# A four-layer graph network on one core: another order of group A's work in rounds 4 to 6

### Which function is being tuned?

```python
x = layernorm(x + sage(x, W, b, src, dst))            # [x, mean of neighbours] @ W + b
x = layernorm(x + lightgcn(edge_index, x))            # 3 sums over neighbours, averaged with x
x = layernorm(x + gcn(x, W1, b1, W2, b2, W3, b3))     # 3 GCN layers with self loops, then propagation
x = layernorm(x + tensor_product(x, edge_attr, edge_weight, ...))
# every layer gathers x[src] and sums over edges with one dst:
sums = segment_sum(x[src] * norm, dst, n)
```

### Which lines change?

On VectorE the scan of A moves ahead of `u_rows(A)` (the residual and the last norm's statistics of A). On PE `x_to_cols(B)` and `edge_out(A)` come ahead of `sage(A)`, and `gcn2(A)` comes behind `edge_in(B)`. On ScalarE `z_rows(A)` (the copy of SAGE's result) moves behind `edge_1(A)`. All of it holds for rounds 4 to 6 only; what is computed is the same.

```diff
 # PE
                 gcn3(B)
                 x2_to_cols(B)
+                if r >= 4:
+                    x_to_cols(B)
+                    edge_out(A)
+                    sage(A)
+                    gcn1(B)
+                    edge_in(B)
+                    gcn2(A)
+                    sage(B)
+                    gcn2(B)
+                    edge_out(B)
+                    return
                 sage(A)
                 x_to_cols(B)
                 edge_out(A)
 # ScalarE
                 x2_cols(B)
-                z_rows(A)
+                if r < 4:
+                    z_rows(A)
                 x_cols(B)
                 u_root(A)
                 edge_1(A)
+                if r >= 4:
+                    z_rows(A)
                 late(part.before(), 1)
 # VectorE
+                scan_first = r in (4, 5, 6)
+                if scan_first:
+                    scan(A)
                 u_rows(A)
-                scan(A)
+                if not scan_first:
+                    scan(A)
```

### Where does the old version spend its time?

The page is one execution under the profiler, slowest core; times in us unless marked ns, Lnnn a source line. Parts: engine busy times, 40 slices in busy tenths (PEclk is TensorE's granted clock), DMA queues, the critical chain, the costliest instruction groups (busy, mean ns, idle before and its releaser), DMA issues.

```text
span 4046.3 us, 77158 instructions
## 1 busy us (share of the span) xinstructions
PE 2845.2 (70%) x16252; PEld 2234.0 (55%) x16252; DVE 3068.2 (76%) x10181; ACT 2032.7 (50%) x5121; POOL 2197.7 (54%) x2217
## 2 busy tenths in 40 slices
PE   4997888788888888432488888888756523366665
PEld 4995666656665665222267666667555322244443
DVE  6888878859997998677678885888533588677766
ACT  0005777767776777211277776777522455311111
POOL 1007777745553554555445543545477565477776
PEclk8558999999998999555599998999877555587777
DMA  4334667676666665999755554555455566433332
GB/s 91 90 81 131 190 188 194 190 174 152 149 149 121 149 147 140 167 175 174 161 151 160 163 150 135 160 164 160 129 153 154 128 159 151 126 99 96 98 98 78
DMA packets 786721, 579.24 MB, mean 143 GB/s; under 512 B 88045, under 2 KB 701261, under 8 KB 786556
## 3 DMA queue, kind: packets, MB, share of 16 engines
q1 hardware_dynamic: 716236, 435.85, 38.4%
q0 software_dynamic: 70400, 142.50, 19.0%
HBM read 336.17 MB, written 243.66 MB: 143 GB/s over the span
## 4 chain that ended last, share of the span: by engine, by line
DVE 29%; POOL 21%; issue 18%; PE 13%; ACT 9%; DMA 4%; SPq 3%; DVEq 1%; ACTq 1%; POOLq 0%
POOL g_src L590 12%; DVE run L1486 6%; POOL g_dst L590 5%; POOL out_dram L644 5%; DMA loc<-table 3%; DVE z_st L1435 3%; DVE u_st L1435 3%; DVE v_sb L1530 3%; DVE v_sb L1527 3%; SPq L301 2%; PE ps_h L700 2%; PE ps_e L700 2%; ACT x_out L985 2%; PE ps_e L754 2%; PE ps_h L677 1%
## 5 line engine op out<-in xcount | busy, mean ns | idle before, releaser
L590 POOL DMA_INDIRECT g_src<-table,index_slot_or_local x1000 | 980.1, 980 | 816.5 <-PE ps_e L666 418.9
L590 POOL DMA_INDIRECT g_src<-table,index_slot_or_zero x600 | 595.9, 993 | 548.2 <-PE ps_e L666 307.1
L1486 DVE TENSOR_TENSOR_SCAN run<-mask,run,ps_e 128x500 f32<-128x500 f32 (+1 forms) x275 | 344.4, 1253 | 172.9 <-PE ps_e L666 136.2
L985 ACT ACTIVATE x_out<-v_sb,u_nb,u_rs 125x128 f32<-125x128 f32 x1000 | 411.2, 494 | 0.0
L590 POOL DMA_INDIRECT g_src<-in_x_dram,index_src x200 | 215.3, 1076 | 347.5 <-PE ps_xT L666 259.8
L671 PE MATMUL ps_r<-ident,run 128*125 128x128 f32 x600 | 127.8, 346 | 374.0 <-DVE run L1486 371.8
L671 PEld LDWEIGHTS ps_r<-ident,run 128*125 128x125 f32 x600 | 97.7, 232 | 437.0 <-DVE run L1486 326.4
L808 PE MATMUL ps_h<-x2T,w_gcn 128*128 128x500 f32 x500 | 263.6, 609 | 61.6 <-ACT x2T L985 46.3
L666 PE MATMUL ps_e<-ident,g_src 125*128 125x125 f32 x1300 | 228.7, 306 | 109.4 <-DMA g_src<-table,index_slot_or_local 94.6
L985 ACT ACTIVATE e_out<-ps_e,col_dv 125x128 f32<-125x128 f32 x500 | 142.5, 368 | 313.1 <-PE ps_e L756 313.1
L677 PEld LDWEIGHTS ps_h<-w_gcn,h2T 128*125 128x125 f32 x2000 | 259.9, 193 | 71.0 <-issue 66.0
(11 more groups left out here) (279 smaller groups left out, 7472.9 us busy)
## 6 DMA issues: line engine op xcount, KB each, us to landing
table<-e_out SPq DMA_DIRECT2D x400, 224.0 KB
g_dst<-table SPq DMA_DIRECT2D x300, 224.0 KB
x_in<-in_x_dram SPq DMA_DIRECT2D x200, 224.0 KB
out_dram<-x_out SPq DMA_DIRECT2D x200, 224.0 KB
table<-loc SPq DMA_DIRECT2D x150, 224.0 KB
loc<-table SPq DMA_DIRECT2D x150, 224.0 KB
g_src<-table,index_slot_or_local POOLq DMA_INDIRECT x1000
work<-in_dst_ext_dram SPq DMA_DIRECT2D x50, 250.5 KB
```

Source lines behind the costliest of these rows:

```text
L590: pool.indirect_dma_start(out=dst[:, j, :], out_offset=None, in_=src, in_offset=bass.IndirectOffsetOnAxis(ap=index[:, j:j + 1], axis=0)).t ...
L985: return nc.scalar.activation(out_, in_, func, bias=bias, scale=scale)
L1486: v.tensor_tensor_scan(run[b][:, :], mask[:, bass.ds(g * C, C)], xT[b][:, :] if r == 0 else ps[e_bank(r, b)][:, 0:C], run[1 - b][:, C - 1: ...
```

### What were the times without the change?

| | before |
|---|---|
| median of 3 runs | 4046.61 us (4046.59 to 4055.05) |
| profiled execution, its own time | 4048.09 us |
| span of its profile | 4046.3 us |
| VectorE busy | 3068.2 us (76%) |
| PE (matmul) busy | 2845.2 us (70%) |
| PE weight load busy | 2234.0 us (55%) |
| GpSimd busy | 2197.7 us (54%) |
| ScalarE busy | 2032.7 us (50%) |
| DMA, mean | 143 GB/s |

### Faster or slower?

Run time went down by 0.69%.

| | before | changed |
|---|---|---|
| median | 4046.6 us (4037.93 to 4055.05, 6 runs) | 4017.88 us (4013.37 to 4030.42, 6 runs) |
| ratio | | 0.9931, 95% interval 0.9912 to 0.9949 |
| profiled execution, its own time | 4048.09 us | 4013.37 us |
| span of its profile | 4046.3 us | 4011.6 us |

The changed kernel was 28.7 us faster in these runs, outside the range of 4026 to 4064 us.

The account below looks back on a forecast made before the run. The prediction took a ring through VectorE, PE and ScalarE, not one engine, to set each pair's period. About 0 per pair plus 2 us lost at three round starts gave 4048 us, range 4026 to 4064 us.

Parts of the forecast that it names:

- the stages between the rounds: Radial-weight stages on PE between rounds: the forecast gave them no term in its sum.
- The ring: Pairs of rounds 4 and 5: VectorE from z_rs to xdT of B, 12.26 us, then PE and ScalarE, 3.59 us.
- Sum per pair: about 0: Pairs of rounds 4 and 5: scan(A) starts 2.9 us earlier, but u_rows(A) is only moved, so no net gain.
- A loss of 0.6 us at each of three round starts: Round starts: VectorE waits for ps_e instead of h3, an estimated 0.6 us each, together 2 us.
- The strongest way to the other side: All 50 pairs: earlier edges of A free z_sd of B, the 1.2 us wait goes, 60 us saved, time 3987 us.
- The slower way: Pairs: ScalarE's delay exceeds its 1.4 us of slack ahead of e_out; 0.4 us per pair costs 20 us.

### Why was the prediction wrong?

The step that failed is the one that left the stages between the rounds out of the sum. In them PE computes radial weights; the prediction put their change at nothing without a reason, and they hold 29.9 of the 34.7 us by which the spans of the two profiled executions differ. The main cause of the measured 28.7 us is their TensorE clock: behind rounds 4, 5 and 6 the kernel before was granted 0.56, 0.72 and 0.55 of the full clock, the changed one 0.84, 0.83 and 0.95. What the new order gains in its own stretch is 7.3 us: 48 steps from pair to pair in rounds 4 and 5 took 15.72 us in place of 15.87 us.

That these stages go by the clock and not by the kernel is shown by a second profile of each. Behind round 4 the kernel before took 50.8 us at 0.56 in one execution and 39.8 us at 0.85 in the other, the changed kernel 40.2 us at 0.84 and 49.5 us at 0.58. With extra matmuls that kept PE busier there, the clock was 0.90 or more in both kernels, the stages behind rounds 4 to 6 were equally long to within 0.7 us, and the two lay 4.8 us apart (4035.23 and 4030.44 us). Run once more beside each other without any addition, they lay 9.9 us apart (4035.5 and 4025.57 us; ratio 0.9978, 0.9956 to 0.9999), 7.0 us by the means. So most of the 28.7 us did not come again.

What sets the level of the clock stays open. Behind round 4 each kernel showed both levels. Behind round 6 all six profiles without extra matmuls went with the order on PE and ScalarE: 0.55, 0.56 and 0.55 (35.0, 34.9 and 34.6 us) with the old order, which the kernel with only VectorE's order changed also has, and 0.95, 0.94 and 0.93 (22.6, 23.0 and 24.1 us) with the new one. All engines run the same program in both kernels in the last 23 pairs of that round, and PE pauses for 2.5 us at the start of the stage in all six, so no reason for it is seen; six profiles don't exclude chance. If the new order gave these 12 us in every execution, the kernels would lie some 18 us apart (7.3 + 12 - 1.5 us, the last for the longer round 6). Side by side they lay 7.0 us apart by the means, with an interval of some 0 to 18 us; all 18 runs of the changed kernel against all 66 of the kernel before, taken at different times, lie 12.4 us apart. So it is not settled whether the new order changes the odds of the high clock.

Point by point:

- **The ring was right.** The prediction said that a pair is set by VectorE from z_rs of B to xdT of B, and then by PE and ScalarE until the next z_rs, and that the change moves work inside it without removing any. The part behind VectorE stayed at 3.58 us (3.59 us before), and VectorE's wait for z_sd at 22.9 us in 19 pairs.
- **"Sum per pair: about 0" was mis-sized.** The term set to zero is 0.15 us per pair, 7.3 us in all. With VectorE's order changed alone the pairs were at 15.71 us, so the gain is VectorE's, and PE's and ScalarE's new order adds nothing to it. It comes from the gaps between starts on VectorE. Before, the scan of A started 0.51 us after the four short operations that end A's statistics (u_mv) began, at 2416.96 us:

```profile
2416.96 0.38 DVE L1438 BATCH_NORM_AGGREGATE u_mv<-u_st 125x2 f32<-125x6 f32 x4
...
2417.47 1.26 DVE L1486 TENSOR_TENSOR_SCAN run<-mask,run,ps_e 128x500 f32<-128x500 f32 x1
```

After, the residual of B (v_sb), which now follows them, starts 0.30 us after their begin (2414.45 to 2414.75 us). The scan now follows x2, a single operation of 0.69 us, and starts 0.61 us after its begin, just as v_sb did there before. In every second pair a part is given back: in round 4 the scan came 0.91 us after x2 where v_sb came 0.78 us after it. Why a scan starts later behind u_mv is not shown: the chain of waits has queue work of 0.08 us at the scan's own line there, but the scan of B starts only 0.39 us after four like operations in both kernels. A sum of durations cannot see this term: it needs the gaps from start to start.
- **The stages between the rounds were taken as fixed**, and so was the time of the kernel before. When the range of 4026 to 4064 us was given, three runs from 4046.59 to 4055.05 us were known. Sixty later runs of the same code, in three lots with medians of 4035.36, 4035.5 and 4038.05 us, reached from 4013.94 to 4062.57 us. Against those, the predicted 4048 us is high even for no change, and the range left out times that the kernel before reaches by itself. Its first profile did show such stages at different clocks: 0.56 behind round 4 and 0.86 behind round 2.
- **A loss of 0.6 us at each of three round starts**, where VectorE would wait for the edges' PSUM bank, did not show: with the extra matmuls the stages ahead of rounds 4, 5 and 6 took 55.5, 43.0 and 42.1 us with the old order and 56.5, 43.2 and 41.4 us with the new one.
- **The strongest way to the other side**, z_sd of B coming earlier and 60 us gained, did not happen; that wait is what it was. The slower way, ScalarE's delay beyond its slack, did not happen either: ScalarE still pauses ahead of e_out of B, for 0.85 us where it was 1.4 us.
- **The new order on PE and ScalarE has its price when VectorE is not changed with it:** with VectorE's old order put back the pairs took 17.07 us and the kernel 4097.7 us, because the copies of SAGE's result, of which A's now stands behind e_out of A, came too late for the statistics (VectorE waited 25.1 us for them in 300 us). The prediction did not say that the parts need each other.

Open is also why the first six runs of the kernel before lay some 11 us above its later ones and the first six of the changed kernel 8 us below its own, by the medians.

### What carries over to other kernels?

When a change saves more than its own stretch can give, compare the stretches that it doesn't touch, with the granted clock beside them, and run the kernel before again for its own scatter before the gain is believed. On a busy in-order engine, look at the gaps from start to start, not at durations alone: here another neighbour made a gap 0.21 us shorter with the same operations. Where the clock of a stage scatters, make it equal in both kernels, here with unused matmuls, and the difference that is left is the change's.

### What did the runs show of the hardware?

The TensorE clock in a stage of 33 to 43 us with pauses of 0.9 to 2.6 us came out at either level in executions of the same code: behind round 4 its mean was 0.56 in one profile of the kernel before and 0.85 in the other. In both it fell after PE had paused for 1.96 us behind the last edge matmul. In the second it rose again after 6.8 us; in the first it stayed at 1.2 GHz for 37.5 us, although PE was busy for most of that time (35.4 of 42.8 us in the stretch). Behind round 6 the same pause of 2.5 us was followed by 85 us at 1.2 GHz in the kernel before, while in the changed kernel the clock stayed high through it. One such stage is worth 11 to 12 us (50.8 against 39.8 us behind round 4 of the kernel before; 35.0 against 22.7 us behind round 6, with x94 and x95 matmuls in the two kernels), and the kernel has several.

The Trainium skill, page "TensorE: Matmul & The Clock Gate", section "What's actually happening", says that the number of slow matmuls at a kernel's start differs from run to run of the same kernel. The traces show a like difference in a stage in mid-kernel (0.56 and 0.85 above). The page puts the cost of this ramp at under 1% of a typical kernel's span; the two profiled executions of the kernel before differ by 17.7 us in four such stages, 0.4% of the span.
